# Fourth attention routes and scatters in its own loop, third block's results are summed in DRAM, last experts' first weights are fetched per tile

## What was changed

- `a3` becomes `fourth_attention`: ranking, counting, placing and scattering of a tile follow it in the same loop. An expert's slots start at a fixed place (2048 rows apart), so that a slot is known before the totals are; a short chain after the last tile works out, for each of the 39 tiles, its expert (`owner`) and where it lies (`at`).
- `m2`: each row of its buffer also carries its slots, weights and token; results are weighed and added by 48 adding scatters into `m2_sum`, where the second-last attention has stored `x`. The fourth attention loads `x` from there, so its gathers and their sums are gone.
- `m3`: `w1` is fetched per tile from DRAM into three buffers; the copies of VectorE are gone. `w2` is loaded during the attention, where `w1` was.
- The buffer of `m3` grows from 4992 to 19456 rows. Both buffers were zeroed twice, by GpSimd's queue (in `a0` and in the local layers); now once, by SyncE's queue in the local layers.

```diff
-                    if l == 0 and t == 1:
-                        zero_slot_buffers(k, pool, ("m2", "m3"))
...
                     k.heads.place_values(sp)
+                    zero_slot_buffers(k, sp, ("m2", "m3"))
...
+M3.stride = B * S
+M3.rows = (M3.e - 1) * B * S + 40 * P
...
-def attention(nc, k, a, d):
+def fourth_attention(nc, k, d):
...
+                def scatter(t):
+                    if t == 0:
+                        pool.wait_ge(zeroed, 16 * nzero)
+                    pool.wait_ge(placed, t + 1)
+                    pool.wait_ge(weighing, 2 * (t + 1))
+                    for i in range(K):
+                        nc.gpsimd.indirect_dma_start(xbuf[:, :], bass.IndirectOffsetOnAxis(slots[:, t, i:i + 1], 0), rows[t % R][:, :], None,
+                                                     bounds_check=m.rows - 1, oob_is_err=False).then_inc(scattered[t % R], 16)
+
+                power(0)
+                every_step(T, (-1, power), (4, power_m), (8, scatter))
...
+                every_step(T, (4, add), (3, invert), (3, scale), (6, log), (2, lambda t: maximum(t, 0)), (6, rank_top), (2, lambda t: maximum(t, 1)),
+                           (6, rank_index), (6, rank_shift), (8, pick), (2, lambda t: maximum(t, 2)), (6, rank_float), (-1, stats), (5, renorm),
+                           (6, rank_onehot), (-1, aggr), (8, place_pos), (-1, eps), (6, rank_chosen), (8, place_slot), (4, add_stats),
+                           (6, rank_sum), (8, weigh), (4, add_aggr), (8, place), (4, add_eps), (8, weigh_rows), (-1, norm))
...
+                def count(t):
+                    pe.wait_ge(ranked, 5 * (t + 1))
+                    if t >= 1:
+                        pe.wait_ge(summed, t)
+                        pe.wait_ge(picking, 3 * (t - 1) + 1)
+                    pe.wait_ge(exped, NG * (min(t + 5, T - 1) + 1))
+                    nc.tensor.matmul(pos_ps, before16[:, :], chosen[t % 2][:, :], start=True, stop=False, skip_group_check=True)
+                    nc.tensor.matmul(pos_ps, k.ones[:, :], sofar[t % 3][:, :], start=False, stop=True, skip_group_check=True).then_inc(counted, 1)
...
+                every_step(T, (0, turn), (6, route_x), (3, turn_p), (3, mix), (5, return_x), (1, lambda t: score(t, 0)), (1, lambda t: score(t, 1)),
+                           (7, count), (1, lambda t: score(t, 2)))
...
-            route(nc, k, m, d, r)
             wide_experts(nc, k, m, d, r)
...
+                def load_w1(t):
+                    if t >= NW:
+                        sp.wait_ge(made, 2 * (t - NW + 1))
+                    e = owner(sp, t)
+                    sp.dma_start(w1[t % NW][:, :, :], d["w1"][bass.ds(e, 1), :, :].rearrange("o (c p) f -> p (o c) f", p=P)).then_inc(w1_in[t % NW], 16)
...
+                    at = sp.value_load(ahead.at[0:1, t:t + 1], min_val=0, max_val=m.rows // R - 1)
+                    sp.dma_start(xb[t % NX][:, :], r.xbuf[bass.ts(at, R), :]).then_inc(x_in[t % NX], 16)
+
+                load_w1(0)
+                for i, sem in enumerate(ahead.scattered):
+                    sp.wait_ge(sem, 16 * m.top * len(range(i, T, len(ahead.scattered))))
+                every_step(N, (0, load_x), (-1, load_w1))
...
-                every_step(N, (0, copy_w1), (0, copy_x), (0, pick), (3, add_b2), (0, weigh), (3, weigh_y))
+                every_step(N, (0, copy_x), (0, pick), (3, add_b2), (0, weigh), (3, weigh_y))
...
+                pool.wait_ge(ahead.x_stored, 16 * (T // 2))
+                for h in range(NH):
+                    if h and h % 2 == 0:
+                        for u in range(2):
+                            pool.wait_ge(summed[u], 16 * HALF_TILES * (h // 2))
+                    for j in range(HALF_TILES):
+                        pool.wait_ge(y_copied, HALF_TILES * h + j + 1)
+                        at = HALF_TILES * h + j
+                        nc.gpsimd.indirect_dma_start(k.m2_sum[:, :], bass.IndirectOffsetOnAxis(dest[:, at:at + 1], 0), y[h % 2][:, j, :], None,
+                                                     bounds_check=B * S - 1, oob_is_err=False, compute_op=ALU.add).then_inc(summed[h % 2], 16)
```

More of the change, by code:

```diff
@@ L352, in attention @@
[L352 to L360, removed]
@@ L372, in attention @@
[L372 to L380, removed]
@@ L382, in later @@
[L382 to L386, removed]
+        x_ps, logit_ps, pos_ps = turned_ps[:, 0:D], out_ps[:, D:D + E], score_ps[2][:, 448:448 + E]
+        x_in, fold_in, vw_in, c3_in = s.sems("xin", NP), s.sem("foldin"), s.sem("vwin"), s.sem("c3in")
+        started, restat, powered, normed, turned, copied, scored = (
+            s.sem(n) for n in ("started", "restat", "powered", "normed", "turned", "copied", "scored"))
@@ L390, in _, with load_x @@
             def _(sp):
[L391 to L395, removed]
+                for n0, n1 in old_runs:
+                    sp.sem_clear(range(n0, n1))
+                def load_x(p):
+                    sp.dma_start(k.x[:, 2 * p:2 * p + 2, :], pair_of(k.m2_sum, p)).then_inc(x_in[p], 16)
+                load_x(0)
                 sp.dma_start(c3[:, :], src.parts).then_inc(c3_in, 16)
@@ L397, in _ @@
                 sp.dma_start(fold[:, :, :, :, :], src.fold).then_inc(fold_in, 16)
[L398 to L420, removed]
+                load_x(1)
@@ new lines, in _ @@
+                for c, (c0, n) in enumerate(PROB_CHUNKS):
+                    sp.dma_start(vw[0:n, :, c, :], src.vw[:, c0:c0 + n, :].rearrange("b p d -> p b d")).then_inc(vw_in, 16)
+                for p in range(2, NP):
+                    load_x(p)
+                ahead.load_router(sp)
+                ahead.load_weights(sp)
+                for p in range(NP):
+                    sp.wait_ge(added, 2 * p + 2)
+                    sp.dma_start(pair_of(k.out, p), k.x[:, 2 * p:2 * p + 2, :]).then_inc(ahead.x_stored, 16)
@@ new lines, in _, with power, power_m @@
+            @block.gpsimd
+            def _(pool):
+                def power(t):
+                    pool.wait_ge(restat, 3 * (t + 1))
+                    nc.gpsimd.tensor_tensor(rstd[t % 2][:, :], ve[t % 2][:, :], k.minus_half[:, 0:1], ALU.pow).then_inc(powered, 1)
+                def power_m(t):
+                    pool.wait_ge(restat_m, 3 * (t + 1))
+                    nc.gpsimd.tensor_tensor(rstd_m[t % 2][:, :], ve_m[t % 2][:, :], k.minus_half[:, 0:1], ALU.pow).then_inc(powered_m, 1)
+                def scatter(t):
[8 more added lines that the diff above has]
+                every_step(T, (-1, power), (4, power_m), (8, scatter))
@@ new lines, in _, with stats, aggr @@
+                for r in rows:
+                    nc.vector.memset(r[:, D:WIDE_PAYLOAD], 0.0)
+                nc.vector.tensor_copy(before16[:, :], k.before[:, :])
+                nc.vector.memset(sofar[0][:, :], 0.0).then_inc(started, 1)
+                dve.wait_ge(started, 1)
+                def stats(t):
+                    dve.wait_ge(x_in[t // 2], 16)
+                    nc.vector.bn_stats(st6[t % 2][:, :], k.x[:, t, :]).then_inc(restat, 1)
+                def aggr(t):
+                    dve.wait_ge(restat, 3 * t + 1)
+                    nc.vector.bn_aggr(mv[t % 2][:, :], st6[t % 2][:, :]).then_inc(restat, 1)
@@ new lines, in add_aggr, with add_eps, renorm @@
+                def add_aggr(t):
+                    dve.wait_ge(restat_m, 3 * t + 1)
+                    nc.vector.bn_aggr(mv_m[t % 2][:, :], st6_m[t % 2][:, :]).then_inc(restat_m, 1)
+                def add_eps(t):
+                    dve.wait_ge(restat_m, 3 * t + 2)
+                    nc.vector.tensor_scalar(ve_m[t % 2][:, :], mv_m[t % 2][:, 1:2], LN_EPS, None, ALU.add).then_inc(restat_m, 1)
+                def renorm(t):
+                    dve.wait_ge(powered_m, t + 1)
+                    if t >= R:
+                        dve.wait_ge(scattered[t % R], 16 * K * (t // R))
+                        dve.wait_ge(returned, t - R + 1)
+                    nc.vector.tensor_scalar(rows[t % R][:, 0:D], k.x[:, t, :], mv_m[t % 2][:, 0:1], rstd_m[t % 2][:, 0:1],
+                                            ALU.subtract, ALU.mult).then_inc(renormed, 1)
@@ new lines, in log, with rank_top, rank_index @@
+                def log(t):
+                    if t == 0:
+                        dve.wait_ge(ahead.router_in, 16 * ahead.router_n)
+                    dve.wait_ge(routed, t + 1)
+                    nc.vector.tensor_tensor(ahead.logits[:, t, :], logit_ps, ahead.bias[:, :], ALU.add).then_inc(logged, 1)
+                def rank_top(t):
+                    dve.wait_ge(logged, t + 1)
+                    nc.vector.max(top[t % 2][:, :], ahead.logits[:, t, :]).then_inc(ranked, 1)
+                def rank_index(t):
+                    dve.wait_ge(ranked, 5 * t + 1)
+                    nc.vector.max_index(idx[t % 2][:, :], top[t % 2][:, :], ahead.logits[:, t, :]).then_inc(ranked, 1)
@@ new lines, in weigh, with place @@
+                def weigh(t):
+                    dve.wait_ge(softened, t + 1)
```

(163 more changed lines are left out.)

801 lines of the change are left out of this document (173 added, 628 removed).

## The computation

```python
# block 3, feed-forward: 2 of 8 experts, capacity 538, hidden 1024
topv, topi = jax.lax.top_k(jax.nn.softmax(xf @ Wg, axis=-1), K)
gates = topv / jnp.sum(topv, axis=-1, keepdims=True)
...
h = jax.nn.gelu(jnp.einsum('ecd,edh->ech', expert_in, W1) + b1[:, None, :])
y = jnp.einsum('ech,ehd->ecd', h, W2) + b2[:, None, :]
out = (gathered * w).reshape(n, K, d).sum(axis=1)      # gathered = y[dest]
# block 4, attention: 16 heads over 77 keys of the context
attn = jax.nn.softmax(jnp.einsum('bhid,bhjd->bhij', q, k) * SCALE, axis=-1)
# block 4, feed-forward: 2 of 8 experts, every token is kept
gates = jax.nn.softmax(x @ Wg + bg, axis=-1)
_, top_idx = jax.lax.top_k(gates, K)
...
# the program
x = x + _L2_ffn_ref(_layernorm(x, axis=-1), ...)
x = x + _L3_xattn_ref(_layernorm(x, axis=-1), ctx_1024, ...)
x = x + _L3_ffn_ref(_layernorm(x, axis=-1), ...)
```

## Where the time went without the edit

| | before |
|---|---|
| time, median of 3 | 2521.37 us |
| the profiled execution's own time | 2524.3 us |
| its span | 2522.4 us |
| busy: PE, PEld | 2125.5 us (84%), 1595.3 us (63%) |
| busy: DVE, ACT, POOL | 1152.1 us (46%), 946.3 us (38%), 640.5 us (25%) |
| mean granted TensorE clock | 0.908 |
| DMA, both ways | 216.86 MB, mean 86 GB/s |

### One profiled run, no edit

The page is one execution under the profiler, slowest core; times in us unless marked ns, Lnnn a source line. Parts: engine busy times, 40 slices in busy tenths (PEclk is TensorE's granted clock), DMA queues, the critical chain, the costliest instruction groups (busy, mean ns, idle before and its releaser), DMA issues. The chain is left out here.

```text
span 2522.4 us, 38466 instructions
## 1 busy us (share of the span) xinstructions
PE 2125.5 (84%) x12388; PEld 1595.3 (63%) x12388; DVE 1152.1 (46%) x3934; ACT 946.3 (38%) x3058; POOL 640.5 (25%) x614
## 2 busy tenths in 40 slices
PE   6996999456699989899989968879996999069998
PEld 3764587334477645467755557758885677069998
DVE  3786244123477742377754335521112665433332
ACT  2652132123366642166652144422221565023332
POOL 5277466431322210022210002220001320322222
PEclk8997899778799989899999978879998999579999
DMA  9701399793400020100000070011113400622221
GB/s 342 266 20 33 128 337 342 184 209 92 137 31 10 11 58 1 35 9 10 10 9 1 15 277 22 16 33 36 36 36 109 175 14 3 211 54 37 36 35 18
DMA packets 146432, 216.86 MB, mean 86 GB/s; under 512 B 34761, under 2 KB 116865, under 8 KB 145334
## 3 DMA queue, kind: packets, MB, share of 16 engines
q1 hardware_dynamic: 103238, 140.79, 16.6%
q0 software_dynamic: 43008, 73.72, 11.8%
HBM read 135.31 MB, written 93.09 MB: 91 GB/s over the span
## 5 line engine op out<-in xcount | busy, mean ns | idle before, releaser
L3281 POOL TENSOR_TENSOR la_invnorm<-la_clamped,all_minushalf 128x16 f32<-128x16 f32 x32 | 92.9, 2902 | 464.6 <-DVE la_clamped L3350 464.6
L2927 ACT ACTIVATE m3e_ht<-m3e_h_bank,m3w_b 128x128 f32<-128x128 f32 x312 | 89.1, 368 | 185.0 <-PE m3e_h_bank L2900 184.8
L3432 ACT ACTIVATE la_probs<-la_probs,la_nb,la_invnorm 128x256 f32<-128x256 f32 x256 | 150.0, 589 | 5.1 <-DVE la_nb L3372 5.1
L2900 PE MATMUL m3e_h_bank<-m3e_xt,m3e_w1e 128*128 128x128 f32 x1248 | 148.3, 278 | 0.1
L2900 PEld LDWEIGHTS m3e_h_bank<-m3e_xt,m3e_w1e 128*128 128x128 f32 x1248 | 145.0, 195 | 0.5 <-DVE m3e_xt L2948 0.5
L2911 PE MATMUL m3e_y_bank<-m_w,m3e_ht 128*128 x624 | 141.0, 380 | 0.0
L900 POOL DMA_INDIRECT m_xbuf<-m0w_rows,m0w_slots x128 | 127.5, 996 | 37.6 <-issue 35.2
L3077 ACT ACTIVATE m2e_ht<-m2e_h_bank,m2w_b 128x270 f32<-128x270 f32 x128 | 62.2, 486 | 179.4 <-PE m2e_h_bank L3042 179.4
L2911 PEld LDWEIGHTS m3e_y_bank<-m_w,m3e_ht 128*128 128x128 f32 x624 | 116.0, 191 | 13.9
L2874 POOL DMA_INDIRECT out<-m3e_y,m3e_dest x39 | 63.1, 1618 | 233.2 <-DVE m3e_y L2971 231.2
L3042 PE MATMUL m2e_h_bank<-m2e_xt,m2w_w 128*128 128x270 f32 x512 | 121.9, 396 | 0.0
(11 more groups left out here) (502 smaller groups left out, 4837.6 us busy)
## 6 DMA issues: line engine op xcount, KB each, us to landing
m0w_wgu<-in_m_gu SPq DMA_DIRECT2D x32, 768.0 KB, 10.3
m2w_w<-in_m_w SPq DMA_DIRECT2D x16, 1024.0 KB, 12.6
m0e_wd<-in_m_down SPq DMA_DIRECT2D x32, 384.0 KB, 11.2
m_xbuf<-all_zeros POOLq DMA_DIRECT2D x24, 429.0 KB, 34.7
m_xbuf<-all_zeros POOLq DMA_DIRECT2D x16, 576.0 KB, 19.2
m0w_xb<-m_xbuf SPq DMA_DIRECT2D x32, 288.0 KB, 8.2
m_xbuf<-all_zeros POOLq DMA_DIRECT2D x24, 360.0 KB, 26.2
m_sum<-all_zeros POOLq DMA_DIRECT2D x16, 512.0 KB, 39.3
```

The source lines that it names most:

```text
L2900: last = nc.tensor.matmul(h_ps[t % 2][half][:, i * R:(i + 1) * R], w1[t % 2][:, c, f0:f0 + P], xt[t % 2][:, c, :], start=c == 0, stop=c == ...
L2927: last = nc.scalar.activation(h_t[t % 2][:, 4 * half + i, :], h_ps[t % 2][half][:, i * R:(i + 1) * R], m.act, bias=ahead.b1[:, bass.ds(e * ...
L3281: nc.gpsimd.tensor_tensor(inv_norm[t % 2][:, :], clamped[t % 2][:, :], k.minus_half[:, :], ALU.pow).then_inc(powered.sem, 1)
L3432: last = nc.scalar.activation(probs[u][:, hh, :], probs[u][:, hh, :], ACT.Exp, bias=nb[u][:, hh:hh + 1], scale=inv_norm[u][:, hh:hh + 1], ...
```

## Forecast, written ahead of the run

TensorE was taken to bound the fourth attention and expert loop, nearly idle for 82.6 us between. Terms -62 + 12 - 4 + 2 - 3 + 2 = -53 us gave 2468 us, 2440 to 2498 in 8 of 10 cases.

## Timing with the edit

The edit saved 2.7% of the run time.

The changed kernel takes 2453.72 us, the median of 8 runs (2450.87 to 2458.58), against 2521.75 us for the kernel before in the same comparison: ratio 0.9731, 95% interval 0.9720 to 0.9743, 68 us less. The profiled execution took 2451.3 us, its span is 2449.5 us, the mean granted clock 0.92 (0.908 before). One more execution, outside the 8, took 2443.8 us.

The account below looks back on a forecast made before the run.

Parts of the forecast that it names:

- The work is spread over the attention loop, and so the gap goes.: Between last logits and first expert tile: routing spread over the fourth attention's loop takes 62 us off the 82.6 us gap.
- What remains, 21 us: After the last logits: last tile's ranking and count, two scatters, owner table, partly overlapped 12.0 us weight load, 2.1 us rows.
- One count more per tile costs TensorE 0.75 us, +12 us.: Fourth attention: one added count per tile, nearer 0.75 us at a higher clock, lengthens 16 tiles by 12 us.
- VectorE absorbs its new operations.: Fourth attention: VectorE, busy 24.57 of 48 us, takes on the routing's new operations.
- The attention starts 4 us sooner.: Fourth attention's start: lost gathers shorten it, though it waits for the third block's last adding scatters; -4 us.
- Zeroing once and off GpSimd, -3 us.: Slot buffers: zeroed once instead of twice, and no longer by GpSimd; -3 us.
- The third block's wider rows cost +2 us.: Third block's experts: buffer rows made wider by the change add 2 us.
- The expert loop stays on TensorE, +2 us.: Last experts: about 7.3 us per tile on TensorE, 1 MB fetches having two tiles of lead; +2 us.
- The way to the other side: Last experts: 1 MB fetches slow adding scatters to 9 us per tile, adding 66 us, 2534 us; any slowdown given 0.04.

## Looking back

### Why the prediction was right, and which terms were mis-sized

The prediction said 2468 us, 53 us less, with a range of 2440 to 2498; measured were 2453.7 us, 68 us less. It rested mainly on one gap, and the size of that term was right. The main cause of the measured gain: between the last logits and the first expert tile TensorE stood nearly idle for 82.6 us, and now does for 20.5 us, as scatters no longer wait for the totals and run, with the ranking, beside the attention. The prediction said that 21 us would remain and 62 go; 62.1 went. A second cause, 12.7 us, is zeroing DMAs that no longer hold up GpSimd in the local layers.

- *The work is spread over the attention loop, and so the gap goes.* Right in size, but half of a mechanism. With all ranking, placing and scattering of the changed kernel moved behind the attention loop the kernel took 2484.7 us, 31 us more, and the gap was 56.3 us: 35.8 us of the 62.1 are overlap with the attention. The other 26 us were gained without it. With one wait more, the first scatter waiting until the experts' totals are summed, the kernel took 2506.6 us and the gap was 81.3 us, as before the change. So 25 us come from fixed slots per expert, which let the scatters start 5 us behind the last logits instead of 29, beside the ranking of the later tiles. The prediction did not separate the two. They are not independent either: without fixed slots no scatter could go out inside the attention loop.
- *What remains, 21 us: two scatters, the owner table and a weight load of 12.0 us that partly overlaps them, 2.1 us for the rows.* The total came out (20.5 us), the parts did not, so its closeness is in part luck. Not two but eight scatters stood behind the last logits, 10.2 us of GpSimd. The first weight fetch overlapped none of them: it was issued 4.3 us after the last scatter. The three first fetches landed in 5.0 to 6.2 us, not 12.0, a figure read from eight loads that were issued together. The first rows, behind such a fetch, took about 4.3 us, and the first tile started 10.3 us after the last scatter.
- *Which part of the routing pays.* With the scatters alone moved behind the loop the kernel took 2477.4 us: 32 scatters, 1.28 us apart on GpSimd, are worth 27 us of gap, the ranking 9 us.
- *One count more per tile costs TensorE 0.75 us, +12 us.* Over-sized. It was read from the old routing stage's two matmuls, 0.6 to 0.7 us each, 64 columns wide and in float32, in a nearly idle engine. The new count has 8 columns and its first matmul is in bf16: behind the loop it takes 0.6 us in all (2134.77 to 2135.37 us, granted clock 0.50). In the full loop it takes 0.25 us of TensorE's sequence, from its start at 2050.96 us to that of the next matmul at 2051.21: the step from tile to tile grew from 10.80 to 11.13 us, the attention in all by 5.8 us, and it shrank by 4.4 us when the counts were moved out. That TensorE has no slack there was right (48.00 of 48 us busy in the steady part, before and after).
- *VectorE absorbs its new operations.* Right: in the steady part it is busy 27.66 of 48 us, where it was 32.98 with the sums of the gathered rows. The 24.57 that the prediction read belong to the end of the loop (2088 to 2136 us), where those sums are nearly over.
- *The attention starts 4 us sooner.* It is 2.7 us, about right: over all eight traces this stretch took 18.5 to 18.6 us with the old code and 15.9 to 16.9 with the new.
- *Zeroing once and off GpSimd, -3 us.* This term failed most: the local layers lost 12.7 us. It was the zeroing's issue time on GpSimd, not its bytes. The kernel before with that zeroing left out took 2507.5 us, 15 us less; the changed kernel with it put back on GpSimd, 50 issues that take 26.1 us, took 2481.0 us, 27 us more. The trace of before had shown it: 12.53 us of issues ahead of a copy for which TensorE waited 11.65 us, in a step of 30.0 us among steps of 15.1 us. The 24 issues that left the first attention brought nothing that can be seen. The GPSIMD Engine Reference of the Trainium skill, in the section "When to use GPSIMD", says that a DMA issued there has its descriptors made by two of the engine's own cores; the trace agrees that such an issue is engine time, with 0.52 us each (12.53 over 24).
- *The third block's wider rows cost +2 us.* Nothing of it is seen: its experts take 257.6 us against 257.9, with 48 adding scatters of 1.46 us each on GpSimd that TensorE never waits for. The attention ahead of it is 4.3 us shorter, which can't be told from scatter: over all eight traces that stretch took 222.3 to 230.9 us, and 224.0 us in a run that had the old code there. In its last part (1632 to 1661 us before, 1622 to 1646 us after) the granted clock was 0.62 before and 0.84 after.
- *The expert loop stays on TensorE, +2 us.* Right, +1.2 us. With the fetch per tile alone, put into the kernel before, the kernel took 2524.7 us, ratio 1.0007 (0.9988 to 1.0026), and the loop 288.2 us instead of 286.1.
- *The way to the other side: fetches of 1 MB more than double the landing of the adding scatters.* It did not happen: 3.8 us before, 3.8 us after, 3.7 us with the fetch alone, at 171 GB/s in place of 34. What the fetches slowed were the loads of rows, issued by the same queue: 6.1 us to landing with the fetch alone, 2.1 us before. Three buffers hid that.

The terms that missed, 10 us on the zeroing, 6 us on the counts, 4 us in the third attention, 2 us on the wider rows and 1 us on the expert loop, lie on the same side. Less the 2 us by which the start was longer and the 1 us that the attention's start fell short, they make up the 20 us between the 53 us and the span's 72.9 us. The medians differ by 68 us, the spans of the two profiled executions by 73.

### What to carry to other kernels

Where a stage between two full loops does small serial work, ask first what its first output waits for: slots that depend on a total of all tokens hold back every scatter, and a fixed region per expert, with a table worked out beside the scatters, was here worth 25 us before any overlap with the attention. Then look for the engine with the longest issue sequence (here GpSimd, 32 scatters in 41 us) and stream that one into the loop; the arithmetic brought less here (9 us against 27). See what is left when the gap has closed: here 10.3 of the 20.5 us stand between the last scatter and the first tile, with a weight fetch that is issued only then. And look at every large filling or zeroing DMA that GpSimd issues within a loop, ahead of something that TensorE waits for: its issue time is the engine's own, and here SyncE's queue gave it for nothing.

### What the runs showed of the hardware

- A plain DMA issued by GpSimd occupied it for 0.52 us, with 24 and with 50 in a row; issued by SyncE the same zeroing (50 DMAs of 371 to 528 KB) ran beside the local layers at no cost in time (799.0 us, against 798.9 without any zeroing there). An indirect scatter occupied GpSimd for 0.97 us and the next one started 1.28 us after it.
- Loading 1 MB took 12.0 us from issue to landing where eight were issued together, and 6.4 us where one was issued per 7.3 us beside row loads and adding scatters. DMA engines busy about 60% of the time did not lengthen an adding scatter (3.8 us), but loads of 132 KB rows that the same queue issued between the 1 MB loads took 6.1 us to land instead of 2.1.
- A count of two small matmuls (8 columns, bf16 and float32) that spans 0.6 us in a nearly idle TensorE, at a granted clock of 0.50 (2133 to 2137 us), takes 0.25 us of a full one at 1.00.
